# A six-layer windowed-attention kernel: another order of instructions in both halves of each pass

**Profiler page.** One profiled execution on the slowest core, in us unless ns is written; L12 is line 12 of the kernel. 1 busy time (PEld: TensorE's weight loads), 2 busy tenths in 40 slices (PEclk: granted clock), 3 DMA queues, 4 the chain that ended last, 5 costly groups with the idle time before them and its releaser, 6 DMA issues. The chain is left out here.

```text
span 622.2 us, 14687 instructions; the slowest of 8 cores (602.2 to 622.2 us)
## 1 busy us (share of the span) xinstructions
PE 596.7 (96%) x5514; PEld 475.4 (76%) x5514; DVE 432.1 (69%) x867; ACT 372.7 (60%) x735; POOL 328.2 (53%) x314
## 2 busy tenths in 40 slices
PE   9999998996999999999999999999999999999987
PEld 7666675784778787888878888788887888878875
DVE  5777746678774966859668587686876857768632
ACT  4776756644654737667376574765846657465452
POOL 2720000056882953869538695385962958728310
PEclk9998999987899999999899999999989999899999
DMA  8300000035231044220442204422035220311300
GB/s 207 113 1 1 2 2 2 0 120 156 55 85 36 17 121 174 69 69 18 119 176 68 70 13 120 179 69 70 5 107 201 65 73 1 102 36 43 94 1 17
DMA packets 33061, 44.78 MB, mean 72 GB/s; under 512 B 5344, under 2 KB 31968, under 8 KB 32224
## 3 DMA queue, kind: packets, MB, share of 16 engines
q1 hardware_dynamic: 19168, 31.26, 17.5%
q10 hardware_dynamic: 13824, 12.59, 6.2%
HBM read 18.41 MB, written 0.26 MB: 30 GB/s over the span
## 5 line engine op out<-in xcount | busy, mean ns | idle before, releaser
L293 POOL TENSOR_TENSOR t_w_attn<-t_w_attn 128x256 f32<-128x256 f32 x96 | 79.2, 828 | 134.7 <-ACT t_w_attn L282 127.2
L298 POOL TENSOR_TENSOR t_attn_in<-t_v_attn 128x512 f32<-128x512 f32 x96 | 130.5, 1369 | 21.9 <-DVE f_laid_k L1637 13.3
L1987 PE MATMUL t_ps<-t_y_t,t_w_vo 128*128 128x256 f32 x384 | 102.0, 416 | 0.8 <-ACT t_y_t L1454 0.8
L1301 POOL TENSOR_TENSOR f_prob<-f_prob,f_rden 128x512 f32<-128x512 f32 x48 | 50.0, 1042 | 85.8 <-DVE f_rden L1659 85.8
L1987 PEld LDWEIGHTS t_ps<-t_y_t,t_w_vo 128*128 128x128 f32 x384 | 80.3, 210 | 14.5 <-ACT t_y_t L1454 1.4
L288 DVE TENSOR_TENSOR t_v_attn<-t_ps,t_straight 128x512 f32<-128x512 f32 x96 | 65.8, 685 | 34.9 <-ACT t_w_attn L282 22.1
L282 ACT ACTIVATE t_w_attn<-t_ps 128x512 f32<-128x512 f32 x96 | 57.1, 596 | 38.2 <-PE t_ps L277 35.5
L275 PE MATMUL t_ps<-t_xs_hi,t_wqk_hi 128*128 128x256 f32 x192 | 65.3, 340 | 2.8 <-issue 1.9
L289 DVE TENSOR_TENSOR t_v_attn<-t_ps,t_crossed 128x512 f32<-128x512 f32 x96 | 65.2, 679 | 0.0
L1885 PE MATMUL t_ps<-t_w_attn,t_head_ones 128*128 128x256 f32 x192 | 61.7, 416 | 0.0
L1637 DVE SCALAR_TENSOR_TENSOR f_laid_k<-f_rn,t_attn_in 128x512 f32<-128x512 f32 x48 | 40.9, 852 | 23.6 <-POOL t_attn_in L298 18.3
(11 more groups left out here) (192 smaller groups left out, 1246.0 us busy)
## 6 DMA issues: line engine op xcount, KB each, us to landing
t_raw<-w_layers SPq DMA_DIRECT2D x6, 2632.0 KB, 11.5
t_k_pairs<-f_laid_k SPq DMA_DIRECT2D x192, 64.0 KB, 2.2
t_q_pairs<-f_laid_q ACTq DMA_DIRECT2D x96, 128.0 KB, 2.4
t_w_attn<-w_attn SPq DMA_DIRECT2D x1, 576.0 KB, 5.1
t_trig<-consts SPq DMA_DIRECT2D x1, 512.0 KB, 6.9
t_attn_in<-x SPq DMA_DIRECT2D x2, 128.0 KB, 3.2
out<-stream SPq DMA_DIRECT2D x1, 256.0 KB, 2.3
t_w_attn<-w_attn SPq DMA_DIRECT2D x1, 196.0 KB, 3.2
```

What stands on the lines that cost most here:

```text
L293: nc.gpsimd.tensor_tensor(out=t.sqs[:, m % 2], in0=t.sq[:, m % 2, 0], in1=t.sq[:, m % 2, 1], op=ALU.add)\
L298: nc.gpsimd.tensor_tensor(out=t.rot[:, k % 3], in0=t.up[:, k % 2], in1=t.vp[:, k % 2, ::-1, :], op=ALU.add)\
L1987: last = nc.tensor.matmul(p_att, w_vo[:, layer_of(it) % 2, head, :], y_t[:, head, :], start=(head == 0), stop=(head == HEADS - 1))
```

**Old kernel.**

| | before |
|---|---|
| median of 3 runs, us | 627.28 (625.03 to 629.58) |
| the profiled execution, us | 623.99 |
| its span on the slowest core, us | 622.2 |
| spans of the other cores, us | 602.2 to 621.6 |
| busy, share of the span: PE / PEld | 96% / 76% |
| busy, share of the span: DVE / ACT / POOL | 69% / 60% / 53% |
| PE instructions | 5514 |

**Reference program.**

```python
# x: (16, 256, 128); HEADS = 16, DIM_HEAD = 64, WINDOW = 32, DEPTH = 6
def attn_layer(x, Wqkv, qs, ksc, Wo):
    q, k, v = split(x @ Wqkv)                 # (b, 16, 256, 64) each
    q, k = l2norm(q) * qs, l2norm(k) * ksc
    q = q * cos * scale + rotate_half(q) * sin * scale
    k = k * cos / scale + rotate_half(k) * sin / scale
    # 8 windows of 32 queries, each against its own and the previous window (64 keys)
    sim  = einsum('bhwie,bhwje->bhwij', q, look(k)) * 8.0      # masked
    out  = einsum('bhwij,bhwje->bhwie', softmax(sim), look(v))
    return out @ Wo

def ffn_layer(x, g, bln, W1, b1, W2, b2):
    a, gate = split(layernorm(x) @ W1 + b1)
    return a * gelu(gate) @ W2 + b2
# each layer: shift_tokens, then attn_layer and ffn_layer, each added to x
```

**Modification.** The order within both halves of a pass is changed on every engine; the arithmetic, the shapes and the number of matmuls stay.

- First half: `negmax`, `den` and `rden` get four slots, the probabilities of quads 2 and 3 are written into a free part of `y_t`, and scores, shifts and exponentials of the four quads follow each other more closely. VectorE copies the second turned quad out (`copy_second_turned`) where ScalarE did before.
- The weight products no longer stand in the first half of odd passes: one part is made in each pass, behind the second group of mixes in the second half.
- Second half: the projections, square sums and halves go in pairs; `mix(it, 1)` and `mix(it, 2)` stand side by side, with mix 1 in the `p_turn` banks.
- `take_ffn_weights` moves on VectorE from the end of the first half to the place before the last two `lay`, and the next layer's weight load waits for it and for the last pairing.

```diff
+        def prob_of(it, u):
+            if it and u >= 2:
+                return y_t[:, 6 + 2 * u:8 + 2 * u, :].rearrange("p h t -> p (h t)")
+            return prob[:, u % 2, :]
+        def turned_by_act(it, u):
+            return QUADS + 3 * (it - 1) + max(u, 1) if it else u + 1
         def mix_bank(it, v, odd):
-            return p_turn[:, odd, :] if it == ITEMS - 1 and v % 2 else p_score[odd]
+            return p_turn[:, odd, :] if it and v == 1 or it == ITEMS - 1 and v == 3 else p_score[odd]
+        def multiplies(it):
+            return it // 2 + 1 < DEPTH
             def load_weights(layer):
+                sp.wait_ge(ffn_w_set, layer)
...
                 if n and prepares(n):
+                    sp.wait_ge(paired[QUADS - 1], PAIRING * (n + 1))
                     load_weights(layer_of(n) + 1)
 # ScalarE, exponentials(it, u)
-                if k >= 2:
-                    act.wait_ge(turned, k - 1)
+                if it:
+                    act.wait_ge(turned, QUADS * it)
 # VectorE
+            def copy_second_turned(it):
+                dve.wait_ge(turned, QUADS * it + 2)
+                dve.wait_ge(mixed, WINDOWS * it)
+                nc.vector.tensor_copy(prob_t[:, 1].rearrange("p w n -> p (w n)"), p_turn[:, 1, :]).then_inc(turned_out_v, 1)
...
                     highest(it, 2)
                     denominators(it, 1)
+                    highest(it, 3)
+                    denominators(it, 2)
                 if feeds:
                     dve.wait_ge(root_inv, b + 1)
                     nc.vector.tensor_tensor(out=xn, in0=p_centred, in1=rstd, op=ALU.mult).then_inc(ln_set, 1)
                 if attends:
-                    highest(it, 3)
-                    denominators(it, 2)
                     denominators(it, 3)
+                    copy_second_turned(it)
...
                 if prepares_ffn(it):
-                    take_ffn_weights(nc, tiles, layer_of(n))
                     take_ffn_bias(nc, dve, tiles, layer_of(n), p_norm)
...
+                    lay(n, 4)
+                    lay(n, 5)
+                if prepares_ffn(it):
+                    take_ffn_weights(nc, tiles, layer_of(n))
+                if makes:
+                    lay(n, 6)
+                    lay(n, 7)
 # TensorE, first half
                     scores(it, 1)
-                if not attends:
-                    keep_warm(WARM_MEAN)
-                if attends:
                     shift(it, 0)
-                if prepares_ffn(it):
-                    multiply_next_weights(layer_of(n), 1)
                 centre(b)
                     shift(it, 1)
                     scores(it, 2)
+                    scores(it, 3)
+                    shift(it, 2)
                 var
                     turn_probs(it, 0)
-                    shift(it, 2)
-                    scores(it, 3)
-                hidden(b, 0)
-                    turn_probs(it, 1)
-                    shift(it, 3)
-                hidden(b, 1), hidden(b, 2)
-                    turn_probs(it, 2)
+                    shift(it, 3)
+                    turn_probs(it, 1)
+                hidden(b, 0), hidden(b, 1)
+                    turn_probs(it, 2)
+                hidden(b, 2)
                     turn_probs(it, 3)
 # TensorE, second half, in one line each (P project, S sum_squares, M mix, A attend, T turn_windows, W weight products)
-  M0 T0 T1 P0 P1 M1 S0 P2 S1 P3 M2 P4 S2 M3 W P5 S3 A0 P6 S4 A1 T2 P7 S5 A2 S6 S7 A3    (W in even passes only)
+  M0 T0 T1 P0 P1 M1 M2 S0 S1 P2 P3 W M3 S2 S3 P4 P5 A0 S4 S5 P6 P7 A1 S6 S7 T2 A2 A3    (W in each pass)
```

More of the change, by code:

```diff
@@ L1162, in transformer_layers @@
         k_pairs, q_pairs = tiles.k_pairs, tiles.q_pairs
-        negmax = sb("negmax", [P, 2, WINDOWS], F32R)
-        den = sb("den", [P, 2, WINDOWS])
-        rden = sb("rden", [P, 2, WINDOWS])
+        negmax = sb("negmax", [P, QUADS, WINDOWS], F32R)
+        den = sb("den", [P, QUADS, WINDOWS])
+        rden = sb("rden", [P, QUADS, WINDOWS])
         prob = sb("prob", [P, 2, WINDOWS * KEYS])
@@ L1193, in transformer_layers @@
             "turned_out", "mixed", "mixed_a", "mixed_v", "attended"))
+        turned_out_v = sem("turned_out_v")
         (x1_set, centred, csq, vared, var_logged, root_inv, ln_set, h_sum, gated, hid_set, out_sum,
@@ L1299, in normalise @@
                 pool.wait_ge(den_inv, QUADS * it + u + 1)
-                p3 = prob[:, u % 2, :].rearrange("p (c k) -> p c k", k=KEYS)
-                nc.gpsimd.tensor_tensor(out=p3, in0=p3, in1=rden[:, u % 2, :].unsqueeze(2).broadcast_to([P, WINDOWS, KEYS]),
+                p3 = prob_of(it, u).rearrange("p (c k) -> p c k", k=KEYS)
+                nc.gpsimd.tensor_tensor(out=p3, in0=p3, in1=rden[:, u, :].unsqueeze(2).broadcast_to([P, WINDOWS, KEYS]),
                                         op=ALU.mult).then_inc(probs_set, 1)
@@ L1345, in _ @@
                 if n < ITEMS:
[L1346 to L1361, removed]
+                    for m in range(0, PROJ, 2):
+                        add_halves(n, m)
+                        add_halves(n, m + 1)
+                        rotate(n, m)
+                        rotate(n, m + 1)
                 if prepares(it):
@@ L1436, in exponentials @@
                 act.wait_ge(shifted, k + 1)
-                if k >= 2:
-                    act.wait_ge(turned, k - 1)
-                nc.scalar.activation(prob[:, u % 2, :], p_score[u % 2][:, :], ACT.Exp, scale=QK_SCALE).then_inc(exped, 1)
+                if it:
+                    act.wait_ge(turned, QUADS * it)
+                elif u >= 2:
+                    act.wait_ge(turned, u - 1)
+                nc.scalar.activation(prob_of(it, u), p_score[u % 2][:, :], ACT.Exp, scale=QK_SCALE).then_inc(exped, 1)
             def copy_turned(it, u):
@@ L1547, in _ @@
                     exponentials(it, 1)
-                if prepares_ffn(it):
-                    take_next_products(layer_of(n), 1)
+                    exponentials(it, 2)
                 if feeds:
@@ L1553, in _ @@
                     copy_turned(it, 0)
-                    exponentials(it, 2)
-                    copy_turned(it, 1)
                     exponentials(it, 3)
@@ L1570, in _ @@
                 if makes:
+                    copy_windows(n, 0)
+                    copy_windows(n, 1)
                     square(n, 0)
                     square(n, 1)
-                    copy_windows(n, 0)
-                    copy_windows(n, 1)
                 if attends:
                     copy_mix(it, 2)
[L1577 to L1580, removed]
-                if attends:
                     copy_mix(it, 4)
                 if makes:
-                    square(n, 4)
+                    invert_norms(n, 0)
+                    square(n, 2)
+                    square(n, 3)
+                if multiplies(it):
+                    take_next_products(it // 2 + 1, it % 2)
                 if attends:
                     copy_mix(it, 6)
-                if prepares(it):
-                    take_next_products(layer_of(it) + 1, 0)
                 if makes:
+                    invert_norms(n, 1)
+                    square(n, 4)
                     square(n, 5)
-                    invert_norms(n, 1)
                     pair_queries(n, 0)
+                    pair_queries(n, 1)
+                    invert_norms(n, 2)
                     square(n, 6)
-                    pair_queries(n, 1)
+                    square(n, 7)
                     copy_windows(n, 2)
-                    square(n, 7)
-                    invert_norms(n, 2)
                 if prepares(it):
@@ L1644, in highest @@
                 dve.wait_ge(scored, k + 1)
-                if k >= 2:
-                    dve.wait_ge(shifted, k - 1)
-                nc.vector.tensor_reduce(negmax[:, u % 2, :], p_score[u % 2][:, :].rearrange("p (c k) -> p c k", k=KEYS), AX.X,
+                if it:
+                    dve.wait_ge(shifted, QUADS * it)
+                nc.vector.tensor_reduce(negmax[:, u, :], p_score[u % 2][:, :].rearrange("p (c k) -> p c k", k=KEYS), AX.X,
                                         ALU.max, negate=True).then_inc(maxed, 1)
@@ L1653, in denominators @@
                 dve.wait_ge(exped, k + 1)
-                nc.vector.tensor_reduce(den[:, u % 2, :], prob[:, u % 2, :].rearrange("p (c k) -> p c k", k=KEYS), AX.X,
+                nc.vector.tensor_reduce(den[:, u, :], prob_of(it, u).rearrange("p (c k) -> p c k", k=KEYS), AX.X,
                                         ALU.add).then_inc(den_sum, 1)
                 dve.wait_ge(den_sum, k + 1)
-                if k >= 2:
-                    dve.wait_ge(probs_set, k - 1)
-                nc.vector.reciprocal(rden[:, u % 2, :], den[:, u % 2, :]).then_inc(den_inv, 1)
+                if it:
+                    dve.wait_ge(probs_set, QUADS * it)
+                nc.vector.reciprocal(rden[:, u, :], den[:, u, :]).then_inc(den_inv, 1)
             def copy_mix(it, w):
@@ L1809, in _ @@
```

(79 more changed lines are left out.)

**Estimate beforehand.** The prediction took TensorE to bound the kernel where the change acts. From 627.3 us it took 5 us of waits for probabilities and 3 us of switches, 619.3 us, and forecast 620 us, range 608 to 631.

**After the run.** The edit cost 2.7% of the run time.

| | before | after | ratio, 95% interval |
|---|---|---|---|
| the timed comparison, us | 627.77 (625.03 to 629.58) | 646.54 (642.46 to 652.16) | 1.027 [1.020, 1.034] |
| the same two kernels, compared again later, us | 611.2 (608.73 to 694.61) | 646.84 (646.3 to 647.38) | 1.059 [1.055, 1.062] |

A forecast was written before the change was run, and what follows sets the result against it.

The forecast's parts named there:

- TensorE bounds the kernel, so the change can win only waits and switches: Odd passes: TensorE busy all 14.30 us of first halves, 24.54 of 24.60 us of second; only waits and matmul-kind switches winnable.
- the counter-case: Late last halves of laid keys and next-pass first maxima: TensorE waits about 1.5 us in ten passes, 634 us; slower 0.16.
- The waits for the probabilities: TensorE's 6.2 us in 8 places before turning probabilities; earlier scores 3, shift 3 and exponentials should win 5 us.
- The switches between kinds of matmul: Second half: about 23 groups become 15, one switch about 0.1 us; up to 8 us in ten passes, counted as 3.
- The weight products only move: Weight products pass from one half of a pass to the other and cost the same, so no gain or loss.

**Why the prediction was wrong.**

The forecast was 620 us with 608 to 631; measured were 646.5 us, and the sign was missed.

**The main cause.** On ScalarE the change puts the issue of the query transfers of quad 1 (`pair_queries(n, 1)`) ahead of `invert_norms(n, 2)` and the last two squares; the cut diff leaves these lines out. ScalarE works through its list in order, and this call waits until VectorE has laid out the projections that it transfers (`lay(n, 3)`, behind the scaling of projections 4 and 5). ScalarE computes nothing for 5.24 us, squares 6 and 7 come late, GpSimd can't add their halves, and TensorE stands nearly still for 2.47 us in front of the last square sums, 24.8 us in 12 places. With that one call moved behind the squares the wait is 4.1 us and the kernel takes 617.5 us (1.0115 of the kernel before), where the changed kernel, compared again, takes 646.8 us (1.0588): 4.7 of 5.9 per cent. The call put ahead of square 6 in the kernel before, and nothing else, costs 3.25 per cent. With the lay moved ahead of one scaling in the changed kernel, and ScalarE's list untouched, the blocked stretch is 1.30 us shorter and the kernel takes 638.5 us.

**Where the time went, half by half.** In the traces I added up the distances between first scores and first mix (first halves) and from there to the next scores (second halves). Five parts of the weight products, 1.0 us each, moved from the first column to the second in the rows marked with a star.

| us in all, by core | eleven first halves | ten second halves |
|---|---|---|
| before, cores 0 to 3 | 165.2 to 167.1 | 227.3 to 227.4 |
| changed, compared again * | 155.5 to 156.5 | 266.4 to 275.6 |
| changed, the one call moved * | 155.8 to 157.0, one core 160.9 | 242.0 to 242.3 |
| the same, GpSimd's last additions earlier * | 166.2 to 171.1 | 233.4 to 233.9 |
| the kernel before with the new first half alone | 164.1 to 165.9, one core 170.8 | 229.7 to 230.1 |

**Point by point.**

- "TensorE bounds the kernel, so the change can win only waits and switches": right as to what can be won. The step that failed is the next one, that nothing new would be waited for except as the counter-case said: the sum has no term for new waits. A TensorE that was busy for 96% of the time was fed by chains with little slack, and the prediction followed the new order on TensorE, VectorE and GpSimd, but not on ScalarE's list. The counter-case named late keys and late maxima (1.5 us in ten passes, 634 us); the mechanism that came was another and larger, late squares: 2.5 us of wait in each of ten passes, which made the second halves 3.0 us longer.
- The waits for the probabilities (I counted 5 of 6.2 us): they fell from 6.2 to 1.0 us, and in the changed kernel the first halves did win about that: 156 us, or 161 with the moved weight products, where they took 166. By itself the new first half won nothing: with it alone the kernel took 1.0075 of the kernel before. Its first halves were only about 1 us shorter on most cores, as waits for the keys' transfers came up (1.9 to 6.1 us), and its second halves were 2.6 us longer, as TensorE waited there for an input that VectorE makes behind weight copies left in their old place. The term was about right in the changed kernel, but the second halves there grew by 34 to 43 us, the moved products set aside.
- The switches between kinds of matmul (I counted 3 us): nothing of it was left. With TensorE's second half in the new order and its waits for the square sums gone, ten second halves took 233.4 to 233.9 us, where before it was 227.4 + 5.0. Some groups that now stand together are shorter, some 0.6 us a pass in all (mixes 1 and 2: 1.93 us for 2.13), but others are longer by as much, the first part of the output product above all (1.86 us for 1.54). Why those are longer is not shown. The Trainium skill, in "Trainium Kernel Development and Optimization", section "Performance Expectations", says that matmul busy time tells badly how near a kernel is to its limit, as matmuls are pipelined. The trace agrees that they overlap: a group of square sums at 338.21 us is booked with 1.38 us, and the next group starts 1.03 us behind its start.
- "The weight products only move": right; from their start to the next start they take 1.09 us in the first halves of before and 1.00 in the second halves of the changed kernel.
- The remaining 1.15 per cent (6.9 us) of the kernel with the one call moved: its first halves are some 4 us shorter than before, the moved weight products set aside, and its second halves 9.7 us longer. Of these, 8.5 us go when GpSimd makes its last additions ahead of a rotation, so they lie in where those additions stand. But then VectorE's lays end late, the first maxima of the next pass are waited for (10.8 us in all), the first halves are 10 us longer, and the kernel takes 618.2 us.

**The clock.** The wait has a second price. In the changed kernel some of the waits of about 2.5 us are followed by a stretch at a granted clock of 0.50. On core 6 the second half takes 27.7 to 27.9 us on such passes where it takes 26.3 to 26.5 otherwise, some 1.4 us, on two passes of ten. On cores 1, 3 and 7 it is seven of ten, and their second halves take 9 us more in all than those of core 6 (275 and 266.4 us); by the 1.4 us, the five further such passes make 7 of the 9. As the slowest core sets the time, this is in the result. The Trainium skill, "TensorE: Matmul & The Clock Gate", section "What's actually happening", says that TensorE's clock is passed on or halved by how busy the engine has lately been; the trace shows it, with 1.00 before the wait, almost nothing for TensorE to do for 2.5 us, and 0.50 for at least 2.3 us behind it, but not after each such wait.

**What to carry to other kernels.**

When the order of a tuned pipeline is changed, write out each engine's list and ask of every entry that waits, a DMA issue on a computing engine above all, what stands behind it and who needs that. Such a block shows as a long row of the engine's DMA queue and an idle time released by "issue", not as the work of another engine. Where the busiest engine already has nearly no waits, taking away the one that ends last can be worth little, since others end just behind it: with the new first half alone, 5.2 us of waits went and the kernel was no faster. Look for the second-latest before pricing the first.

**What the runs showed of the hardware.**

The same kernel before took 627.8 us in the first comparison and 610.5 and 611.2 us in the later ones, while the changed kernel took 646.5 and 646.8. The profiled execution of the kernel before in the first comparison shows lower mean clocks on cores 4 to 7 (two cores of each die here):

```profile
core 1: 604.8 us, clock 0.992
core 2: 602.2 us, clock 0.994
...
core 5: 622.2 us, clock 0.956
core 6: 620.5 us, clock 0.958
```

and on core 5 there are stretches at 0.81 in the second half of a pass, where TensorE has no pause:

```profile
337.00:340.00 3.00, 3.00 (x17) 2.62 (x17) 1.29 (x2) 0.46 (x2) 2.96 (x3) 0.81 0.62 167
```

Cores 0 to 3 of that execution spanned 602 to 609 us, near the later medians. So the loss was measured as 2.7 per cent where the kernel before was slowed on cores 4 to 7, and as 5.9 per cent in the later comparison, which is the one to go by. The base of the forecast, 627.3 us, was such a slowed time too. That was not a matter of the chip in use alone: beside the later times of 609 to 614 us the kernel before once took 685.23 us, with cores 0 to 3 at a mean clock of 0.83 to 0.86, and once 694.61 us, with cores 4 to 7 at 0.81 to 0.84. No run here shows what sets this off, or why the changed kernel took the same time in both comparisons. The Trainium skill, "TensorE: Matmul & The Clock Gate", section "Seeing it yourself", tells of a limiter that takes a whole die to 13/16 of the clock under dense matmuls on three or more of its cores; 13/16 is 0.8125, and the rows show 0.81 on core 5, with lowered means on cores 4 to 7 together. But it was not there each time all eight cores were at work: in the executions of 609 to 614 us every core had a mean clock of 0.98 to 1.00.
